# Early loads of x, late loads of weights centred by ScalarE, and ScalarE's root as first estimate of the inverse deviations

### Which function is being tuned?

```python
x = x + conv(ln_c(x), weight)        # sign of x, sign of the weights, plus a product term of three neighbours
t = tokens(x)                        # 1024 tokens of 64 channels per image
t = t + ffn(ln_t(t))

def ffn(x):                          # 8 experts, 2 chosen per image
    logits = mean(x, axis=1) @ Wr + br
    w = softmax(softmax(logits) * scale)       # scale relieves overloaded experts
    top_w, top_i = top_k(w, 2); top_w = softmax(top_w)
    h = gelu(x @ W1[e] + b1[e]); y = h @ W2[e] + b2[e]
    return layer_norm(sum(top_w * y) + x) * gamma + beta
```

### Which lines change?

**Loads.** x of pairs 4 and 5 go out behind the stack of pair 0, x of 6 and 7 behind those of pairs 1 and 2. w1 goes behind the stack of pair 4, w2 and b2 behind that of 5, the small weights behind those of 6 and 7.

**Centring.** `expert_weights` leaves VectorE. ScalarE does it just before the first Exp (`centre_expert_weights`): for each of the eight experts a copy with an accumulated sum, then an addition of the mean with the sign turned; the same for b2.

**Roots.** For groups 0 to 3 and the last one (`ROOTED`), six steps of the estimate are left out. ScalarE takes the root of the transposed variances (`root(g)`), VectorE its reciprocal, and the Newton step follows as before. Three table loads are written out: Sqrt at the start, Exp after the centring, Sqrt ahead of the last squares; the one for Gelu stays.

```diff
@@ -37,7 +37,8 @@
 
 C_CENTER, C_SUM, C_IOTA8, C_PART, C_EYE, C_ONES = 0, 128, 160, 168, 169, 185
 C_LOAD = C_ONES + 128
-C_ID32 = C_LOAD + 16
+C_EPS = C_LOAD + 16
+C_ID32 = C_EPS + 1
 C32 = C_ID32 + 128
 
 C_NEGMEAN, C_SPREAD, C_ID16 = 0, 128, 640
...
@@ -50,6 +51,7 @@
 GROUPS = len(GROUP)
 GROUP += [(PAIRS + p,) for p in range(PAIRS)]
 GROUP_OF = {n: g for g, members in enumerate(GROUP) for n in members}
+ROOTED = tuple(range(GROUPS)) + (GROUPS + PAIRS - 1,)
 SQ_SLOTS = 3
 SQ_HALVES = (PAIRS - 1, 2 * PAIRS - 1)
 SPREAD_BANK = (5, 5, 5, 0, 5, 2, 5, 2)
...
@@ -82,6 +84,7 @@
     c[0:16, C_EYE:C_EYE + 16] = np.eye(16)
     c[:, C_ONES:C_ONES + 128] = 1.0
     c[:, C_LOAD:C_LOAD + 16] = TOK / CAPACITY
+    c[:, C_EPS] = EPS_LN * RSTD_SCALE ** -2
     c[:, C_ID32:C_ID32 + 128] = np.eye(128)
     d = np.zeros((128, C16), np.float16)
     for b in (0, 64):
...
@@ -286,24 +293,28 @@
             for p in range(1, 4):
                 sp.dma_start(xs[:, p, :], x_pairs[p]).then_inc(s_x[p], 16)
 
+            def load_x(p):
+                sp.dma_start(xs[:, p, :], x_pairs[p]).then_inc(s_x[p], 16)
+
             def load_weights(p):
 
-                if p == 1:
+                if p == 4:
                     for b in range(2):
                         sp.dma_start(w1f[IMG[b], :, :], W1.rearrange("e d f -> d e f")).then_inc(s_w1, 16)
-                elif p == 2:
+                elif p == 5:
                     sp.dma_start(w2f[:], W2.rearrange("e f d -> f e d")).then_inc(s_w2, 16)
                     sp.dma_start(b2f[:], b2).then_inc(s_w2, 16)
-                elif p == 3:
-                    sp.dma_start(c32[:, C_ID32:C32], const32[:, C_ID32:C32]).then_inc(s_id32, 16)
-                    sp.dma_start(b1f[:], b1).then_inc(s_w, 16)
-                    sp.dma_start(brs[:], br.rearrange("(o e) -> o e", o=1).broadcast_to([N_IMG, EXPERTS]))\
-                        .then_inc(s_w, 16)
-                elif p in (4, 5):
-                    b = IMG[p - 4]
+                elif p in (6, 7):
+                    b = IMG[p - 6]
                     sp.dma_start(wr[b, :], Wr).then_inc(s_w, 16)
                     sp.dma_start(gam[b, :], gamma.rearrange("(d o) -> d o", o=1)).then_inc(s_w, 16)
                     sp.dma_start(bet[b, :], beta.rearrange("(d o) -> d o", o=1)).then_inc(s_w, 16)
+                    if p == 6:
+                        sp.dma_start(b1f[:], b1).then_inc(s_w, 16)
+                        sp.dma_start(brs[:], br.rearrange("(o e) -> o e", o=1).broadcast_to([N_IMG, EXPERTS]))\
+                            .then_inc(s_w, 16)
+                    else:
+                        sp.dma_start(c32[:, C_ID32:C32], const32[:, C_ID32:C32]).then_inc(s_id32, 16)
 
             def stack_signs(p, b):
 
...
@@ -336,8 +347,8 @@
 
             for p in range(PAIRS):
                 stack_pair(p)
-                if p + 4 < PAIRS:
-                    sp.dma_start(xs[:, p + 4, :], x_pairs[p + 4]).then_inc(s_x[p + 4], 16)
+                for q in ((4, 5), (6,), (7,))[p] if p < 3 else ():
+                    load_x(q)
                 load_weights(p)
             def select_w1(p):
 
...
@@ -557,6 +568,7 @@
                 nc.tensor.matmul(b1_ps, b1f[:], hot[:], start=True, stop=True).then_inc(s_route_pe, 1)
 
             def chosen_b2():
+                pe.wait_ge(s_w2c, 2 * (EXPERTS + 1))
                 pe.wait_ge(s_route["dense"], 2)
                 for b in range(2):
                     mm = nc.tensor.matmul(b2_ps[IMG[b], :], b2f[:], wden[:, 0, b * PAIRS:(b + 1) * PAIRS],
...
@@ -661,6 +673,7 @@
             act.dma_start(c32[:, 0:C_ID32], const32[:, 0:C_ID32]).then_inc(s_c32, 16)
             act.dma_start(cw[:], conv_w).then_inc(s_cw, 16)
             act.dma_start(c16[:], const16).then_inc(s_c16c, 16)
+            nc.scalar.preload_act_table(ACT.Sqrt)
             act.wait_ge(s_cw, 16)
             nc.scalar.activation(cws[:], cw[:], ACT.Sign).then_inc(s_cw_sign, 1)
 
...
@@ -715,6 +728,14 @@
                 nc.scalar.activation(dev, spread_ps[ASIDE].rearrange("q h n -> q (h n)"), ACT.Copy)\
                     .then_inc(s_dev, 1)
 
+            def root(g):
+
+                run = len(GROUP[g]) * QUARTER
+                act.wait_ge(s_vt, g + 1)
+                nc.scalar.activation(deviation[:, 0:run // 32, :],
+                                     var_t[:, 0:run].rearrange("q (a c) -> q a c", c=32)[:, :, 0:2], ACT.Sqrt,
+                                     bias=c32[:, C_EPS:C_EPS + 1], scale=RSTD_SCALE ** -2).then_inc(s_root, 1)
+
             for p in range(4):
                 signs_of(p)
             keep_conv(0)
...
@@ -727,14 +748,18 @@
             square(1)
             keep_conv(2, (1,))
             signs_of(6)
+            root(0)
             square(2)
             keep_conv(3)
             signs_of(7)
-            for p in (4, 5):
-                square(p - 1)
-                keep_conv(p)
+            square(3)
+            keep_conv(4)
+            square(4)
+            root(1)
+            keep_conv(5)
             square(5)
             keep_conv(6, (0,))
+            root(2)
             keep_deviation()
             keep_conv(6, (1,))
             keep_conv(7)
...
@@ -744,6 +769,23 @@
 
             act.wait_ge(s_u_pool, 1)
             nc.scalar.activation(dev, us[:, ASIDE, :], ACT.Copy, accum_out=usum[:, ASIDE:ASIDE + 1]).then_inc(s_usum, 1)
+
+            def centre_expert_weights():
+
+                act.wait_ge(s_w2, 32)
+                for e in range(EXPERTS):
+                    nc.scalar.activation(w2j[:, e, :], w2f[:, e, :], ACT.Copy, scale=-1.0 / CH,
+                                         accum_out=w2m[:, e:e + 1]).then_inc(s_w2c, 1)
+                nc.scalar.activation(b2j[:], b2f[:], ACT.Copy, scale=-1.0 / CH, accum_out=b2m[:]).then_inc(s_w2c, 1)
+                act.wait_ge(s_w2c, EXPERTS + 1)
+                for e in range(EXPERTS):
+                    nc.scalar.activation(w2f[:, e, :], w2f[:, e, :], ACT.Identity,
+                                         bias=w2m[:, e:e + 1]).then_inc(s_w2c, 1)
+                nc.scalar.activation(b2f[:], b2f[:], ACT.Identity, bias=b2m[:]).then_inc(s_w2c, 1)
+
+            root(3)
+            centre_expert_weights()
+            nc.scalar.preload_act_table(ACT.Exp)
 
             for n, (source, result, shift) in enumerate(((logit[:, 0, :], expo[:, 0, :], neg_top[:, 0:1]),
                                                          (logit[:, 1, :], expo[:, 1, :], neg_top[:, 1:2]),
...
@@ -787,8 +829,10 @@
 
                     act.wait_ge(s_res[p], 16)
                     nc.scalar.activation(xs[:, p, :], xs[:, p, :], ACT.Identity, bias=bet[:]).then_inc(s_beta, 1)
+            nc.scalar.preload_act_table(ACT.Sqrt)
             for h in range(2):
                 square(2 * PAIRS - 1, h)
+            root(GROUPS + PAIRS - 1)
 
             for n, (p, h) in enumerate(((PAIRS - 2, 0), (PAIRS - 2, 1), (PAIRS - 1, 0))):
                 act.wait_ge(s_sum, n + 1)
...
@@ -837,7 +881,7 @@
 
             pool.wait_ge(s_route["offsets"], 2)
             pool.wait_ge(s_route["picks"], 1)
-            pool.wait_ge(s_w2c, 4)
+            pool.wait_ge(s_w2c, 2 * (EXPERTS + 1))
             for p in range(PAIRS):
                 select_w2(p)
                 keep_residual(p)
...
@@ -873,18 +917,6 @@
                 nc.vector.tensor_scalar(cwo[:, 0, :, 1, 1, :], cws[:, :, 2, :], 0.5, None, ALU.mult).then_inc(s_cw_ord, 1)
                 nc.vector.tensor_scalar(cwo[:, 1, :, 1, 0, :], cws[:, :, 2, :], 0.5, None, ALU.mult).then_inc(s_cw_ord, 1)
 
-            def expert_weights():
-
-                dve.wait_ge(s_w2, 32)
-                nc.vector.tensor_reduce(w2m[:], w2f[:], AX.X, ALU.add).then_inc(s_w2c, 1)
-                nc.vector.tensor_reduce(b2m[:], b2f[:], AX.X, ALU.add).then_inc(s_w2c, 1)
-                dve.wait_ge(s_w2c, 2)
-                mean = w2m[:].rearrange("q (e o) -> q e o", o=1).broadcast_to([128, EXPERTS, CH])
-                nc.vector.scalar_tensor_tensor(out=w2f[:], in0=mean, scalar=-1.0 / CH, in1=w2f[:],
-                                               op0=ALU.mult, op1=ALU.add).then_inc(s_w2c, 1)
-                nc.vector.scalar_tensor_tensor(out=b2f[:], in0=b2m[:].broadcast_to([EXPERTS, CH]), scalar=-1.0 / CH,
-                                               in1=b2f[:], op0=ALU.mult, op1=ALU.add).then_inc(s_w2c, 1)
-
             steps = [0]
 
             def step(i):
...
@@ -905,6 +937,8 @@
                 dve.wait_ge(s_vt, g + 1)
                 step(V.tensor_scalar(v, var_t[:, 0:run].rearrange("q (a c) -> q a c", c=32)[:, :, 0:2],
                                      RSTD_SCALE ** -2, EPS_LN * RSTD_SCALE ** -2, ALU.mult, ALU.add))
+                if g in ROOTED:
+                    return
                 step(V.tensor_scalar(y.bitcast(I32), v.bitcast(I32), -0.5, MAGIC, ALU.mult, ALU.add))
                 step(V.tensor_tensor(out=a, in0=y, in1=y, op=ALU.mult))
```

(11 more changed lines are left out.)

### What did one profiled run look like?

The page is one execution under the profiler, slowest core; times in us unless marked ns, Lnnn a source line. Parts: engine busy times, 40 slices in busy tenths (PEclk is TensorE's granted clock), DMA queues, the critical chain, the costliest instruction groups (busy, mean ns, idle before and its releaser), DMA issues.

```text
span 163.3 us, 2545 instructions
## 1 busy us (share of the span) xinstructions
PE 145.4 (89%) x733; PEld 51.8 (32%) x733; DVE 105.8 (65%) x278; ACT 90.8 (56%) x139; POOL 46.8 (29%) x59
## 2 busy tenths in 40 slices
PE   7599994999598995997589999999999999999991
PEld 2143441333233331332233333323333233323430
DVE  1478503359958799795310346978877777869890
ACT  3539394454725636301686676666675857864222
POOL 8104996527720050000016555756200000000000
PEclk9999999699999999999999999999999999999999
DMA  5984899997624000000004666666655030303006
GB/s 166 365 230 148 209 248 258 226 245 139 148 48 101 0 0 2 0 4 0 6 22 117 160 157 159 166 153 156 147 209 200 6 128 0 128 0 128 4 2 257
DMA packets 13039, 19.77 MB, mean 121 GB/s; under 512 B 3096, under 2 KB 8608, under 8 KB 13024
## 3 DMA queue, kind: packets, MB, share of 16 engines
q1 hardware_dynamic: 11504, 14.91, 33.1%
q0 software_dynamic: 1152, 4.19, 10.6%
q10 hardware_dynamic: 368, 0.50, 0.9%
HBM read 6.47 MB, written 4.19 MB: 65 GB/s over the span
## 4 chain that ended last, share of the span: by engine, by line
PE 59%; DVE 20%; DMA 8%; SPq 4%; issue 3%; ACT 2%; ACTq 1%; POOL 1%; DVEq 0%; POOLq 0%
PE ps L577 19%; PE ps L589 18%; PE ps L421 6%; PE ps L447 6%; DMA c<-in_const 4%; DMA stack<-signs 3%; DVE us L949 3%; PE ps L388 2%; PE ps L605 2%; DVE us L945 2%; DVE stat L913 2%; PE ps L621 2%; DVE var_t L904 2%; DVE rstd_t L933 2%; DVE stat L909 1%
## 5 line engine op out<-in xcount | busy, mean ns | idle before, releaser
L776 ACT ACTIVATE signs<-ps,b1sel 128x512 f32<-128x512 f32 x64 | 39.5, 687 | 19.3 <-PE ps L577 19.3
L577 PE MATMUL ps<-us,w1sel 64*128 64x512 f32 x128 | 31.8, 615 | 1.3 <-ACT w1sel L763 1.3
L589 PE MATMUL ps<-signs,w2sel 128*64 128x512 f32 x128 | 31.0, 605 | 0.0
L421 PE MATMUL ps<-stack,cwT 128*64 128x512 fp8e4 x192 | 25.1, 409 | 2.3 <-DMA stack<-signs 2.1
L834 POOL TENSOR_TENSOR w2sel<-w2f,picks 128x64 f32<-128x64 f32 x32 | 12.5, 428 | 36.6 <-issue 36.0
L709 ACT ACTIVATE sq<-us 128x1024 f32<-128x1024 f32 (+1 forms) x18 | 17.3, 962 | 7.5 <-DVE us L945 5.4
L278 POOL TENSOR_TENSOR signs<-edge,signs 128x1024 fp8e4<-128x1024 f16 x7 | 14.5, 2077 | 10.2 <-DVE edge L273 9.9
L1058 DVE SCALAR_TENSOR_TENSOR us<-ps,b2sel,us 128x1024 f32<-128x1024 f32 (+1 forms) x9 | 10.4, 1164 | 10.0 <-PE ps L589 9.9
L577 PEld LDWEIGHTS ps<-us,w1sel 64*128 64x128 f32 x128 | 11.0, 186 | 18.0 <-issue 10.6
L388 PE MATMUL ps<-xs,c 128*128 128x512 f32 x32 | 16.1, 615 | 0.0
L482 PE MATMUL ps<-zeros 128*128 128x512 f16 x55 | 14.9, 412 | 1.2 <-DVE zeros L848 1.2
(11 more groups left out here) (107 smaller groups left out, 135.9 us busy)
## 6 DMA issues: line engine op xcount, KB each, us to landing
xs<-conv POOLq DMA_DIRECT2D x8, 512.0 KB, 4.1
xs<-in_x SPq DMA_DIRECT2D x7, 512.0 KB, 6.2
out<-xs SPq DMA_DIRECT2D x6, 512.0 KB, 2.7
stack<-signs SPq DMA_DIRECT2D x16, 144.4 KB, 4.2
stack<-signs SPq DMA_DIRECT2D x14, 144.5 KB, 4.6
out<-xs SPq DMA_DIRECT2D x4, 256.0 KB, 2.2
w1sel<-in_L_ffn_W SPq DMA_DIRECT2D x28, 32.0 KB, 2.1
xs<-in_x SPq DMA_DIRECT2D x2, 256.0 KB, 3.4
```

Source lines behind the costliest of these rows:

```text
L421: mm = nc.tensor.matmul(conv_ps[p][IMG[b], h, :], cwT[:, b, r, t, :], rows[:, at:at + ROWS_HALF, t:t + W], start=(r == 0 and t == 0), stop ...
L577: mm = nc.tensor.matmul(hid_ps[b][:, h, :], w1sel[IMG[b], k, p, :], us[IMG[b], p, h * HALF:(h + 1) * HALF], start=True, stop=True)
L589: mm = nc.tensor.matmul(y_ps[IMG[b], h, :], w2sel[:, k, b, p, :], hid[:, k, b, h * HALF:(h + 1) * HALF], start=(k == 0), stop=(k == 1), sk ...
L776: nc.scalar.activation(hid[:, k, b, h * HALF:(h + 1) * HALF], hid_ps[b][:, h, :], ACT.Gelu, bias=b1sel[:, col:col + 1]).then_inc(s_gelu, 1)
```

### How fast was the old version?

| | us |
|---|---|
| median of 3 runs | 165.43 (163.08 to 165.51) |
| the profiled execution | 165.1, its span on the core 163.3 |
| TensorE busy | 145.4 (89%), 733 matmuls |
| VectorE busy | 105.8 (65%) |
| ScalarE busy | 90.8 (56%) |
| GpSimd busy | 46.8 (29%) |

### Did it help?

Faster: a run takes 3.1% less time than it did.

The changed kernel took 159.16 us (median of 4 executions, 158.03 to 159.99) against 164.25 us (163.03 to 165.51) for the kernel before. The ratio is 0.969, with a 95% interval of 0.9605 to 0.9775: faster. In a second set it gave 160.04 against 164.57, ratio 0.9727 (0.9633 to 0.9821), which reaches just past 0.98, so by itself it would not settle a gain of 2%. The profiled execution took 159.99 us, its span 158.1.

What follows compares the result with a forecast made beforehand. TensorE's expert phase, 64 us, was taken to stay, with gains before it and in the tail. Terms 3.0 + 0.9 + 1.3 + 0.7 + 0.3 = 6.2 took 165.1 to 158.9, median 159.2; range 156.8 to 162.2 us.

Steps and rivals of the forecast that it cites:

- Term 1: Convolution 2: signs of pair 2 land earlier, so it starts sooner at full clock; 3.0 us gained, bounds 0 to 3.8.
- the price for pair 1: Convolution 1: x of pair 5 ahead of pair 1's signs delays them by 0 to 1.6 us, taken as 0.8.
- The clock part: Convolution 2 keeps the full clock, so its matmuls take 2.8 and not 4.50 us; 1.7 us gained.
- The removed centring: VectorE's four instructions on w2, near 31 us, lay in its wait for TensorE; removing them is worth nothing.
- Terms 2 and 3: Roots of groups 0 and 2: first spread 0.9 us sooner (bounds 0 to 1.76), pair 4's 1.3 (0.9 to 1.59).
- Term 4: Root of group 3, wholly exposed: 0.85 us less on VectorE, 0.15 taken off for the fills, so 0.7 gained.
- Term 5: Tail: VectorE's chain 0.85 us shorter, but pair 7's spread stood only 0.24 behind the input additions; 0.3 gained, bounds 0.2 to 0.8.
- Part 3: Centring on ScalarE before the first Exp: 6.2 us of work in 6.7, costing zero, bounds 0 to 0.6.
- Rival B: ScalarE becomes last before the routing, Exp waits for centring and a doubled table load; up to 161.0 us, chance 0.14.
- A2: Pair 1 is not delayed and the first spread's gain comes out full; 157.5 us or somewhat lower, chance 0.10.
- C: Convolution 2: signs of pair 2 still land after 25.6, wait and clock loss stay; 162.2 us, chance 0.12.
- D: Slower: ScalarE's lateness idles TensorE in the routing, expert phase starts at 1.2 GHz; under 2 us within 2%; chance 0.04.

Runs made afterwards that it cites:

- the second profile: The profile of the changed kernel itself measured again, nothing edited; that set's median was 160.04 us, ratio 0.9727 to the kernel before.
- loads undone: The changed kernel with SyncE's queue of loads as before, roots and ScalarE's centring kept: 163.36 us, ratio 0.990 to the kernel before.
- w1 early: The changed kernel with only the two loads of w1 back between the signs of pairs 1 and 2: 161.27 us.
- roots alone: The kernel before with only the roots added, old order of loads and centring on VectorE: 162.61 us, ratio 0.987.
- Roots undone: The changed kernel with VectorE's old estimate everywhere, loads and ScalarE's centring kept: 162.57 us, ratio 0.989 to the kernel before.
- last root undone: The changed kernel with the last group estimated as before and no table load ahead of the last squares: 160.10 us.

### Why was the prediction right, by its steps?

Between the two profiles the parts are: C0-S0 4.73, S0-S4 1.33, S4-U 0.73, M-E 0.69, less 0.81 for a later start and 1.47 for the clock at U. That is 5.2, the difference of the spans. Up to U the sum had 5.9 for 6.8, in the tail 0.3 for 0.7, so 6.2 for 7.5, and the two things that it did not hold took back 2.3. For the profiled execution 158.9 was forecast and 159.99 measured. That the median came out at the 159.2 of the forecast is luck: the sum started from a median of 165.43, which a fourth execution brought to 164.25, 1.2 lower, and the medians differ by 5.1 and not by 6.2, 1.1 less.

**Term 1, loads.** Forecast 3.0, measured 3.78 (C0 to the matmul behind convolution 2: 17.03 and 13.25). The mechanism held: w1 was what kept the signs of pair 2. The step that failed in size is the price for pair 1. I took 0.8 us of delay; convolution 1 started 5.33 after convolution 0 and not 5.14, in the second profile 5.14, and at most 5.48 in any with this queue, so 0 to 0.3. The DMA engines moved 344 and 434 GB/s between 15 and 17 us, with the early x in front and from 16.26 the signs of pair 1, above the 311 that I had used:

```profile
15.00:16.00 1.00, 1.00 (x7) 0.32 (x5) 1.00 (x1) 1.00 (x3) 1.00 (x1) 1.00 0.88 344
16.00:17.00 1.00, 1.00 (x11) 0.56 (x12) 1.00 (x1) 1.00 (x4) 0.23 (x1) 1.00 1.08 434
```

Another size was off: I had the signs of pair 2 issued 1.0 us sooner; measured from C0 it is 0.5 (4.79 and 4.30), as their products came later than my 19.0. They were in time all the same. The clock part, 1.7, I had booked as certain. The waits of 1.75, 1.76 and 1.89 us in loads undone, w1 early and roots alone were not followed by the lower clock, the wait of 2.07 in the profile before was, and 14 of the 38 executions of the kernel before in the later sets had a clock of 1.00, so no fall in that record. So the order of loads is worth 1.7 to 2.1 us, and 1.6 more only where the clock falls.

**The removed centring.** Costed at nothing, and so it was in the profiles compared. But its cover was thin: behind it VectorE waited only 1.17 us more for TensorE. Roots alone shows an execution where it was gone. That the change takes a wait for a load out of VectorE's queue is a possible gain that I didn't name.

**Terms 2 and 3.** 0.9 and 1.3 forecast, 0.95 and 1.33 measured (from the matmul behind convolution 2 to S0 10.24 and 9.29). Roots undone confirms 1.34 for the second and brings the wait of 1.76 back for the first.

**Term 4.** 0.7, measured 0.73, by two errors that cancel, which is luck. The reciprocal took 0.35 and not 0.3 and VectorE waited 0.24 and not 0.2, so the six steps gave 0.74 and not 0.85. The 0.15 for the fills did not come: the spread stood ready at 65.15, while VectorE was at the tokens of pair 5.

**Term 5, tail.** 0.3 forecast, 0.69 measured between the profiles and again with the last root undone. The failed step is that I stopped at the wait of 0.24 of the spread. The additions behind it waited for `normalise` too, which VectorE now starts 0.76 sooner behind M.

**Part 3.** Nothing, as forecast. 6.2 us of ScalarE's work were expected in 6.7, it took 5.8 (62.55 to 68.38), and 0.94 were left. Rival B fell: its doubled table load did not exist, and centring was below its estimate.

**The rivals.** A2's first half came nearly true (0 to 0.3 us of delay for pair 1), its second did not: 0.62 us of the spread's wait is left. C did not come in the changed kernel; two of the profiles with its queue show late signs, by 0.38 and 0.52 us. Of D the loss of clock is real: it fell at U in six of the 13 profiles after the change, costing 1.4 to 1.7 us of U-M in four and 2.8 and 4.1 in two, where I had said under 2. I had tied it to a late ScalarE. It comes without that, behind the routing's own gaps; that these cause it is favoured and not shown.

### What carries over to other kernels?

Look at what stands in the transfer queue ahead of the transfer that an engine waits for, and move what is used late behind it; w1 cost nothing anywhere else (S4-U is 16.15 with it late and 16.14 with it early). A work item with a wait for a load doesn't belong in the queue of an engine that others wait for, even if it is free in one profile; one execution here showed its price. When a chain on one engine is shortened, follow each later wait for it to the end of the kernel, and book a clock loss only with the chance that it comes.
